# Windowed attention on eight cores: channels by half and head, six projection products of 64 columns a group, and GpSimd's products without waits between them

### Which function is being tuned?

```python
# first stage: attention in windows of 4 x 4 pixels, shifted by 2, 8 heads of 8 channels
qkv = xt @ w1.T + b1                       # 64 channels -> 64 x 3
qkv = jnp.roll(qkv.reshape(b, ht, wd, c, 3), (-2, -2), axis=(1, 2))
Q, K, V = ...                              # (b, 8 heads, 14, 14, 16 pixels, 8)
wei = einsum('bhijpe,bhijqe->bhijpq', Q, K) / sqrt(8) + pos_emb[...] (+ masks at the edges)
attn = softmax(wei, axis=-1)
out = einsum('bhijpq,bhijqe->bhijpe', attn, V)
h = out.reshape(b, ht * wd, c) @ w2.T + b2
# then: concatenate 32 text rows, an attention layer, a routed layer of experts,
# a second attention layer, and a gated feed-forward layer, each with a layernorm and a residual
```

### Which lines change?

The channels in `qkv` lay by group of heads (partitions 0 to 63 and 64 to 127) and inside it by half of the windows (32 partitions each). They now lie by half of the windows and inside it by head. So a projection's 64 output channels are neighbours, and one product of 64 columns writes what two of 32 columns wrote: six products a group in place of twelve. The products with `w2` read the same 32 partitions in another order, and the tables of the bias, the weight and the masks are laid out to match. GpSimd's three products of a group no longer wait for each other by a semaphore; they still signal it for TensorE and VectorE.

```diff
                     for s in range(3):
-                        for heads in range(2):
-                            for half in range(2):
-                                to = heads * C + half * C // 2
-                                last = pe.matmul(p_proj[to:to + C // 2, s * HT:(s + 1) * HT], w1[lane:lane + C, s, heads * C // 2:(heads + 1) * C // 2],
-                                                 rows[:, half * HW:(half + 1) * HW], start=True, stop=True, tile_position=(lane, to))
+                        for half in range(2):
+                            to = half * C
+                            last = pe.matmul(p_proj[to:to + C, s * HT:(s + 1) * HT], w1[lane:lane + C, s, :],
+                                             rows[:, half * HW:(half + 1) * HW], start=True, stop=True, tile_position=(lane, to))
                     last.then_inc(proj_done, 1)
...
                             for heads in range(2):
-                                r0 = heads * C + half * C // 2
+                                r0 = half * C + heads * C // 2
...
                     spread(q, g, 0, scale, 2, q_ready)
-                    pool.wait_ge(q_ready, g + 1)
                     spread(kexp, g, 1, mask, NH, kexp_ready)
-                    pool.wait_ge(kexp_ready, g + 1)
                     wait(pool, vw_done, g - 1)
                     spread(vexp, g, 2, near, NH // 2, vexp_ready)
-                    pool.wait_ge(vexp_ready, g + 1)
...
-    head = lane // C * NH // 2 + lane % (C // 2) // (C // NH)
+    head = lane % C // (C // NH)
...
-                                     (lane[:, None] // (C // 2) % 2 == np.arange(2)) * (C / NH) ** -0.5], 1).astype(np.float32)
+                                     (lane[:, None] // C == np.arange(2)) * (C / NH) ** -0.5], 1).astype(np.float32)
```

More of the change, by code:

```diff
@@ L2146, in layout @@
     by_head = np.arange(C).reshape(C // NH, NH).T.reshape(-1)
-    twice = lambda w: np.tile(w.reshape(2, 1, C // 2, -1), (1, 2, 1, 1)).reshape(P, -1)
     d["tok_w1"] = a["L0_tok_w1"].reshape(C, 3, C)[by_head].transpose(2, 1, 0)
-    d["tok_b1"] = twice(a["L0_tok_b1"].reshape(C, 3)[by_head])
-    d["tok_w2"] = twice(a["L0_tok_w2"].T)
+    d["tok_b1"] = half(a["L0_tok_b1"].reshape(C, 3)[by_head])
+    d["tok_w2"] = half(a["L0_tok_w2"].T)
     d["tok_b2"] = half(a["L0_tok_b2"].reshape(C, 1))
```

### Where does the old version spend its time?

The page is one execution under the profiler, slowest core; times in us unless marked ns, Lnnn a source line. Parts: engine busy times, 40 slices in busy tenths (PEclk is TensorE's granted clock), DMA queues, the critical chain, the costliest instruction groups (busy, mean ns, idle before and its releaser), DMA issues. The chain is left out here.

```text
span 1531.9 us, 37590 instructions; the slowest of 8 cores (1498.6 to 1531.9 us)
## 1 busy us (share of the span) xinstructions
PE 1358.9 (89%) x12187; PEld 803.0 (52%) x12187; DVE 1166.3 (76%) x2134; ACT 977.9 (64%) x1983; POOL 424.0 (28%) x495
## 2 busy tenths in 40 slices
PE   5999887599999999999997987379999999999948
PEld 4776554144444333333333544368888888886512
DVE  4677557589999998887756354189999999999834
ACT  3566655166666666767764443159999999999530
POOL 5788513500000000000002224434444343441112
PEclk9999898599999999999997989589999999999969
DMA  6100039805230000000000000000000000000000
GB/s 82 19 4 4 3 97 248 190 21 91 60 89 1 1 2 1 2 1 1 2 1 17 1 7 13 21 1 1 1 1 1 1 1 1 1 1 1 0 1 12
DMA packets 41125, 38.56 MB, mean 25 GB/s; under 512 B 32578, under 2 KB 37571, under 8 KB 40420
## 3 DMA queue, kind: packets, MB, share of 16 engines
q1 hardware_dynamic: 38698, 29.26, 8.9%
q0 software_dynamic: 1952, 6.44, 1.8%
q10 hardware_dynamic: 288, 0.46, 0.1%
HBM read 22.92 MB, written 13.22 MB: 24 GB/s over the span
## 5 line engine op out<-in xcount | busy, mean ns | idle before, releaser
L1012 DVE TENSOR_REDUCE t_mx<-t_ps 128x1 f32<-128x454 f32 (+1 forms) x721 | 417.7, 626 | 66.2 <-PE t_ps L812 49.9
L1136 ACT ACTIVATE rows<-t_ps 128x832 f32<-128x832 f32 (+7 forms) x550 | 334.6, 655 | 148.3 <-PE t_ps L831 144.8
L1620 DVE TENSOR_REDUCE nmx_all<-c_ps 128x1 f32<-128x912 f32 (+3 forms) x416 | 379.7, 974 | 29.8 <-PE c_ps L1539 28.0
L1708 ACT ACTIVATE c_ps<-c_ps,nmx_all 128x912 f32<-128x912 f32 (+3 forms) x416 | 372.4, 901 | 32.2 <-DVE nmx_all L1620 30.7
L1539 PE MATMUL c_ps<-c_stackq,c_stackk 128*128 128x456 f32 (+2 forms) x1456 | 358.2, 385 | 11.6 <-DVE c_stackk L1613 7.1
L1539 PEld LDWEIGHTS c_ps<-c_stackq,c_stackk 128*128 128x128 f32 (+1 forms) x1456 | 252.2, 187 | 83.1 <-issue 61.5
L812 PE MATMUL t_ps<-Ks,Qs 96*128 96x454 bf16 (+1 forms) x700 | 249.2, 369 | 21.3 <-DVE t_mx L1012 19.3
L831 PE MATMUL t_ps<-Qs,Ks 99*128 99x416 bf16 (+7 forms) x1100 | 227.3, 290 | 7.8 <-ACT rows L1136 4.2
L843 PE MATMUL t_ps<-rows,V 128*17 128x416 f32 (+6 forms) x2200 | 190.5, 416 | 0.7 <-ACT rows L1136 0.6
L831 PEld LDWEIGHTS t_ps<-Qs,Ks 99*128 99x128 bf16 (+1 forms) x1100 | 97.0, 99 | 106.7 <-issue 61.0
L812 PEld LDWEIGHTS t_ps<-Ks,Qs 96*128 96x128 bf16 x700 | 64.8, 97 | 159.2 <-issue 142.9
(11 more groups left out here) (245 smaller groups left out, 1649.3 us busy)
## 6 DMA issues: line engine op xcount, KB each, us to landing
Ks<-k_parts SPq DMA_DIRECT2D x3, 1188.0 KB, 14.1
k_parts<-XH SPq DMA_DIRECT2D x9, 288.0 KB
Ks<-k_parts SPq DMA_DIRECT2D x3, 792.0 KB, 8.1
h_rows<-rows SPq DMA_DIRECT2D x2, 896.0 KB, 6.2
v_rows<-V SPq DMA_DIRECT2D x2, 850.0 KB, 25.5
h_rows<-rows SPq DMA_DIRECT2D x2, 768.0 KB
XH<-in_w_qk SPq DMA_DIRECT2D x1, 1536.0 KB
Qs<-q_parts SPq DMA_DIRECT2D x6, 208.0 KB, 7.2
```

The costliest lines, as they stand in the source:

```text
L1012: dve.tensor_reduce(mx[:, t % 2, h, k:k + 1], pb[:, 5 + n % RING, 0:min(KU, N - k * KU)], AX.X, ALU.max, negate=True).then_inc(mu_free, 1)
L1136: act.activation(prob[0:m, s % 2, 2 * pair:2 * pair + 2, 0:w], scored[:, :, 0:w], ACT.Exp).then_inc(p_full, 1)
L1620: dve.tensor_reduce(nmx_all[0:w, G, n:n + 1], block_of(w, n % UT), AX.XY if len(places(n % UT)) == 2 else AX.X, ALU.max, negate=True).then ...
L1708: act.activation(scores, scores, ACT.Exp, bias=nmx_all[0:w, G, n:n + 1], accum_out=es_all[0:w, G, n:n + 1]).then_inc(exp_done, 1)
```

### How long did it take before?

| what | before |
|---|---|
| median of 3 runs | 1538.09 us (1535.58 to 1541.21) |
| the profiled execution, its own time | 1533.49 us |
| its span, slowest core | 1531.9 us |
| spans of the cores 0 to 3, and 4 to 7 | 1526.7 to 1531.9 us, and 1498.6 to 1501.2 us |
| TensorE busy, slowest core | 1358.9 us (89%) |
| VectorE busy | 1166.3 us (76%) |
| ScalarE busy | 977.9 us (64%) |
| GpSimd busy | 424.0 us (28%) |
| last `vexp` of the first stage starts | 176.34 us |

### What was expected?

GpSimd was taken to bound the first stage; without its waits the ring and TensorE would, the period falling from 3.81 to about 3.52 us. 38 x 0.29 = 11 us gave 1527.5 us, range 1518 to 1537 us.

### Faster or slower?

New time over old: 0.9877, so faster.

The changed kernel took 1520.91 us (median of 6 runs, the kernel before beside it 1536.84 us). The ratio of the comparable runs is 0.9877, with a 95% interval of 0.9829 to 0.9924; it leaves out the executions that ran in a slower state, with a lower granted clock on one die.

A forecast was written before the change was run, and what follows sets the result against it.

The forecast's parts named there:

- GpSimd sets the pace: First stage: GpSimd's 3.81 us a group is 3.20 us work and 0.61 us gaps; without waits about 3.4 us.
- The six wide projections give TensorE little: First stage, TensorE's projections: same array stretch filled for the same time, only issue saved; 0.1 us a group allowed.
- The fall of 0.29 us a group: First stage: period expected to fall from 3.81 to about 3.52 us once GpSimd's waits are gone.
- The softmax's ring between VectorE and ScalarE: First stage: VectorE's 2.81 us, an exponential of about 0.4 us and two handovers of some 0.15 us, about 3.5 us.
- its busy share of 36.80 of 40 us: First stage, kernel before: TensorE's busy time, taken as 3.50 us of work in a 3.81 us group.
- The sum, 38 groups at 0.29 us, 11 us: First stage: some 38 of 42 groups run at the steady pace, the first wait for transfers; 11 us gained.
- Nothing behind the stage gives it back: Rest of the kernel: the gain stays by rule, since every core finishes the first stage sooner.
- The way to the other side, by TensorE's clock: Behind the stage: a further 40 us at clock 0.71 would cost 15 us, about 1542 us; slower by over 0.3%: 0.06.

The follow-up runs named there:

- 3.715 us: Changed kernel plus six tiny products of 4 columns a group, written where nothing reads: 1535.28 us beside 1536.8 us.
- the two kernels that paused with 237 instructions a group: Old kernel without GpSimd's three waits, 1539.47 us beside 1538.13 us; changed kernel with twelve projections, 1531.6 us beside 1536.8 us.
- 241 instructions a group: Changed kernel with each of the seven products that apply the probabilities split into two of 64 columns: 1540.76 us beside 1536.62 us.
- The kernel with 201 instructions a group: Changed kernel with the probabilities applied for four of a group's seven window pairs only: 1522.94 us beside 1538.13 us.

### Why was the prediction too small?

The main cause: the two parts of the change work only together. GpSimd's waits held the first stage at 3.81 us a group; with them gone TensorE sets the pace, and there the number of its instructions counts, because it pauses at the boundaries of its blocks of 256 instructions until the next block has been brought. Six projections in place of twelve take 24 of 237 instructions from every group. With the waits alone taken away a group took 3.716 us on average, with both parts 3.479 us, with neither 3.833 us. So a third of the gain a group is the waits' and two thirds come with the projections, which alone, with the waits kept, gave nothing (3.826 us).

- **GpSimd sets the pace, its three gaps are what its own waits cost; without them 0.05 to 0.1 us each would be left.** Right but for the size of what is left. Without the waits its three products run in 3.12 us, each starting some 0.04 us before the one ahead of it ends, and its idle time of 0.31 to 0.44 us stands ahead of `q`, for VectorE's bias.
- **The six wide projections give TensorE little; the array is filled for the same time and only issue is saved; 0.1 us a group allowed.** This is the step that failed. Its first half is right: undisturbed, twelve projections take 0.71 us and six 0.72 us, and the fastest groups are even 0.01 us shorter with twelve. What it took for small was the issue of the instructions: with twelve projections in the changed kernel the mean group grew from 3.479 to 3.662 us, 0.18 us. Nearly all of TensorE's added idle time, 0.176 of 0.182 us of pauses a group, stood at one place of each block of 256 instructions. The fall of 0.29 us a group that the prediction expected from the waits was therefore not theirs: taken away alone they gave 0.12 us, 3.833 to 3.716 us.
- **The cause is the number of instructions, not the width of a product.** With the wide projections kept and 28 instructions added elsewhere in a group, the pauses rose to 0.433 us a group and the mean to 3.992 us, although the same columns were streamed. And each pause ends when a block arrives: with the waits alone taken away, TensorE went on 1.23 to 1.58 us after a packet of 16,384 bytes had landed through its instruction queue, at all 105 boundaries with a pause, and in none of the nine kernels did it cross a boundary less than 1.13 us after a landing. The Trainium skill, "Runtime: NRT & Kernel Launch", section "Instruction fetch mechanics", says that an engine's instructions are refilled in blocks of 16 KiB, 256 instructions, and that crossing a boundary is mostly hidden. The size agrees with this trace: the queue moved 1.69 MB in 103 packets after and 1.75 MB in 107 before, 16.4 KB each. How much is hidden depends here on the pace: 0.23 us of each group of 3.72 us was lost at boundaries where 237 instructions stood in an undisturbed 3.404 us, and 0.012 us where they stood in 3.715 us.
- **The softmax's ring between VectorE and ScalarE closes in about 3.5 us and sets the new pace, with TensorE.** Wrong in its size, and so in what sets the pace. The time between VectorE's steps ahead of the exponential and behind it shrank from 1.00 us to 134.81 - 134.02 = 0.79 us. VectorE's timeline of the changed kernel, from the softmax's end to its next start:

```profile
133.59 0.43 DVE L281 TENSOR_TENSOR a_p_s<-a_p_s,a_stat 128x256 f32<-128x256 f32 x1
...
134.81 0.42 DVE L285 TENSOR_REDUCE a_stat<-a_p_s 128x16 f32<-128x256 f32 x1 [0.38 <-ACT a_p_s L341]
```

  Of that, 0.38 us is idle; in the rest VectorE adds the next group's bias. With three of seven windows left out of TensorE's work it shrank to 0.57 us, where the prediction had allowed 0.7 us, and VectorE went round in 3.35 us, never in less than 3.34 us. So the ring is 3.35 us long and stands just behind TensorE's 3.42 us. TensorE sets the pace: projecting one slice of three twice lengthened the undisturbed group by 0.19 us, to 3.608 us. Its chain is 3.42 us, not the 3.50 us that came from its busy share of 36.80 of 40 us in the kernel before; why that share read higher is not shown.
- **The sum, 38 groups at 0.29 us, 11 us.** The mean group fell by 0.354 us. Over the 31 steps between groups 10 and 41 that is 11.0 us; the first ten groups and the stage's tail add 2.2 us, which makes the 13.2 us. The measured ratio stands for 18.9 us. So of the 8.3 us by which the forecast gain of 10.6 us was too small, the traces show 2.6 us, the larger fall a group; where the other 5.7 us come from is not shown. The ratio's interval, a gain of 11.7 us to 26.3 us, also holds the traces' 13.2 us alone.
- **Nothing behind the stage gives it back.** Right: both dies end 13.3 us earlier. The way to the other side, by TensorE's clock, did not come: the mean clock of both dies is 0.002 higher.

What stays open: when the next block is fetched. At the mean pace a block of 256 lasted 4.01 and 3.96 us in the two kernels that paused with 237 instructions a group, and 4.24 us with 241. Its packet took 0.9 to 1.5 us and started 0.8 to 2.5 us after the boundary ahead of it with the waits alone taken away, and up to 3.0 us after it with 241 instructions a group; what sets that start is not shown. The kernel with 201 instructions a group still paused for 0.106 us. No run here took other traffic from the instruction queue.

### What carries over to other kernels?

A change that takes nothing off an engine's undisturbed work can still be worth its instructions: in a stage where TensorE runs many small products back to back, count its instructions a microsecond, look for idle time put down to "issue" inside a run of equal products, and see whether these pauses stand 256 instructions apart. Two parts of a change that each look worthless alone (here 0.01 us and 0.12 us of 0.35 us a group) may be two limits one behind the other; price each part at the pace that the other one allows. The reverse is dear: seven products made fourteen of half the columns cost 0.51 us a group here.

### What did the runs show of the hardware?

- TensorE can pause at the boundaries of its instruction blocks. With 237 instructions in an undisturbed 3.404 us, 113 of 121 pauses stood at one place of a block of 256, 0.234 us a group; with 237 in 3.715 us they were 0.012 us.
- A block of 256 instructions comes as one packet of 16,384 bytes. In nine kernels TensorE never crossed into a new block less than 1.13 us after a packet had landed; behind a pause it was 1.42 us (median, waits alone taken away).
- Twelve products of 64x32 weights and six of 64x64 take TensorE the same time, 0.71 and 0.72 us.
- A product of 64x64 weights with only 4 columns moved cost 0.30 / 6 = 0.05 us of TensorE's chain, against 0.72 / 6 = 0.12 us with 112 columns moved.
- GpSimd's product behind a product without a semaphore between them starts 0.04 us before the other ends by the profile; with a wait on its own semaphore it starts 0.14 to 0.27 us after.
